# A four-decoder chain for 64 sequences: setup loads in two groups from two issuing engines, block-diagonal weights built on chip, event counters set by GpSimd

## Chip, cores and metric

One core of one Trainium2 chip. The metric is the device time of one launch in microseconds (us); lower is better.

## What is computed

Four transformer decoder layers with cross-attention run one after the other on x (64 sequences x 128 positions x 128 channels, float32) and a context of 64 x 77 x 128. Layer 0 is the one whose weights the change rebuilds: its three projections are one 8x8 matrix each, used by all 16 heads.

```python
v = value.reshape(B, -1, 16, 8) @ wv      # wv, wk, wq: 8x8
k = key.reshape(B, -1, 16, 8) @ wk
q = query.reshape(B, -1, 16, 8) @ wq
...
x = layernorm(attention + query, g1, beta1)
ff = relu(x @ w_ff1 + b_ff1) @ w_ff2 + b_ff2
return layernorm(ff + x, g2, beta2)
```

Layer 1 has self- and cross-attention with heads of 8 and rotary tables, layer 2 grouped-query attention with heads of 64 and a gated feed-forward, layer 3 self- and cross-attention with heads of 32. Every weight and bias is read once from HBM.

## The kernel before

**Tiling.** One sequence is one tile: 128 positions on 128 partitions. Four sequences are in flight, each in a context c = 0 to 3 with its own buffers. A loop over 16 groups of four is software pipelined: `START` (line 43) gives each step of a sequence a time on each engine, `woven` (line 126) sorts the steps into one order per engine, and `turns` (line 471) writes that order three times: a first turn in which steps of not yet existing sequences are skipped, a hardware loop of 15 turns (`Fori(1, ITERS)`), and a last turn that drains. SyncE has its own loop for input loads and output stores.

**Counters.** Each engine tells the others of its progress by semaphores, 22 kinds of events (`EVENTS`) for each of four contexts. As skipped steps never happen, all 88 start at twice their count a turn. TensorE sets them at lines 613 to 615. In its first turn TensorE still has to increment the PSUM bank semaphores of the steps it skips (`skip`, line 629; the increment is at 634).

**Setup.** SyncE issues the list `once_loads` (lines 510 to 534; issued at 566), 51 DMAs: output projections `Wo`, layer 1's `W1s` and `W1c`, layer 3's `W5`, layer 2's `W2q`, `W2k`, `W2v`, then `W4`, `Wgate`, `host` (identity, causal mask and rotary tables), the feed-forward weights `Wup` and `Wdown`, ten broadcast `rows` and three `mlp_bias`. Then it waits for GpSimd's memsets (`cleared`: W0, part of t1.probs, and each context's c_in and keys_in; lines 1048 to 1052) and issues `cleared_loads` (line 569), 70 DMAs: 22 vectors into the cleared t1.probs, and 48 blocks of 8x8 into the diagonal of `W0`, 16 for each of wq, wk and wv. The input loads of the first four sequences follow, five each (lines 573 to 578).

All of the other four engines wait for every one of these 121 loads:

```python
ALL_IN = 16 * (len(once_loads) + len(cleared_loads))
...
pe.wait_ge(weights_in, ALL_IN)
```

TensorE does so at line 602, ScalarE at 958, GpSimd at 1057, VectorE at 1105. Then VectorE clears its buffers (1106 to 1119), makes constants from the identity (1120 to 1128), spreads the rotary tables (1130) and permutes halves of vectors and weights (1137 to 1145), and says `shapes_set`. TensorE turns the tables (605 to 609), ScalarE evacuates them (960 to 962, `tables_set`), VectorE makes the row of summed biases (1148 to 1152, `consts_set`). TensorE waits for both, sets the counters, and starts on the first turn; its first product of real input is the transpose at line 643.

Of the kernel before, what the change touches and what calls it, by code (L numbers as in the profile page):

```python
# [288 lines left out]
def build(nc, ins, consts, out):  # L289
    nc.disable_value_cache = True  # L290
    ctx = ExitStack()
    with ctx:
# [6 lines left out]
        w_in = {n[:2] + n[8:] if n[0] == "L" else n: ap for n, ap in ins.items()}  # L299

        W0 = sb("W0", [128, 3, 128])
        W1s = sb("W1s", [128, 3, 128])
        W1c = sb("W1c", [128, 3, 128])
        W2q = sb("W2q", [128, 1024])
# [92 lines left out]
            cs.append(t)  # L397
        pairs = [ctx.enter_context(nc.psum_tensor(f"pair{b}", [128, 1024], F32)) for b in range(NBANK // 2)]

        weights_in = sem("weights_in")  # L400
        cleared = sem("cleared")
        dve_step = sem("dve_step")
# [102 lines left out]
        def k_heads(c, a):  # L505
# [4 lines left out]
        once_loads = [(Wo[a][:, 0, :] if n == 1 else Wo[a][:, :, :], blocks(name, n)) for a, (n, name) in enumerate(  # L510
            ((1, "L0_w_out"), (1, "L1_sa_wo"), (1, "L1_ca_wo"), (8, "L2_Wo"), (4, "L3_w_out1"), (4, "L3_w_out2")))]
        for w, names in ((W1s, ["L1_sa_wq", "L1_sa_wk", "L1_sa_wv"]), (W1c, ["L1_ca_wq", "L1_ca_wk", "L1_ca_wv"])):
            for i, n in enumerate(names):
                once_loads.append((w[:, i, :], w_in[n]))
        for i, n in enumerate(("L3_w_q", "L3_w_k", "L3_w_v")):
            once_loads.append((W5[:, 512 * i:512 * i + 512], w_in[n]))
        for half in range(2):

            for j in range(4):
                once_loads.append((W2q[:, 512 * half:512 * half + 512].rearrange("p (m j d) -> p m j d", m=4, j=4)[:, :, j, :],  # L520
                                   w_in["L2_Wq"][:, 256 * j:256 * j + 256].rearrange(
                                       "p (m s d) -> p m s d", m=4, s=2)[:, :, half, :]))
            once_loads.append((W2k[:, 128 * half:128 * half + 128].rearrange("p (j d) -> p j d", j=4),
                               w_in["L2_Wk"].rearrange("p (j s d) -> p j s d", j=4, s=2)[:, :, half, :]))
        once_loads += [(W2v[:, :], w_in["L2_Wv"]), (W4[:, :], w_in["L3_w_qkv"]),
                       (Wgate[:, :], w_in["L2_Wgate"]), (host[:, :], consts)]
        for n, (u, d) in enumerate((("L0_w_ff1", "L0_w_ff2"), ("L1_fc1_w", "L1_fc2_w"), ("L2_Wup", "L2_Wdown"),
                                    ("L3_w_ff1", "L3_w_ff2"))):
            once_loads += [(Wup[n][:, :], w_in[u]), (Wdown[n][:, :, :], blocks(d, 4))]
        for i, n in enumerate(ROWS):  # L530
            once_loads.append((rows[:, i, :], w_in[n].rearrange("(o n) -> o n", o=1).broadcast_to([128, 128])))
        for i, n in enumerate(MLP_BIAS):
            if n:
                once_loads.append((mlp_bias[:, i, :], w_in[n].rearrange("(m p) -> p m", p=128)))


        t0, t1 = cs[0], cs[1]
# [12 lines left out]
        for i, n in enumerate(("L1_sa_bv", "L1_ca_bv")):  # L550
            k = SUMMED.index(OUT_BIAS[1 + i])
            for x in range(2):
                cleared_loads.append((v_bias[:, i, 2 * k + x:2 * k + x + 1], w_in[n].rearrange("(p o) -> p o", o=1)))
        for i, n in enumerate(("L0_wq", "L0_wk", "L0_wv")):
            for h in range(NH):
                cleared_loads.append((W0[8 * h:8 * h + 8, i, 8 * h:8 * h + 8], w_in[n]))
        ALL_IN = 16 * (len(once_loads) + len(cleared_loads))
        N_LOADS = 5

        ctx.enter_context(nc.allow_non_contiguous_dma(reason="vectors, once, and the key mask"))  # L560
# [1 line left out]

        @block.sync
        def _(sp):
            for dst, src in once_loads:
                sp.dma_start(dst, src).then_inc(weights_in, 16)
            sp.wait_ge(cleared, 2 + 2 * NC)
            for dst, src in cleared_loads:
                sp.dma_start(dst, src).then_inc(weights_in, 16)

            def load(c, b):
                t = cs[c]
                sp.dma_start(t.x_in[:, :], w_in["x"][b]).then_inc(loaded[c], 16)
                sp.dma_start(t.c_in[0:SK, :], w_in["ctx_1024"][b]).then_inc(loaded[c], 16)
                sp.dma_start(t.mask_in[:, :], w_in["mask_Bx1xSxS2_ff0"][b, 0]).then_inc(loaded[c], 16)
                sp.dma_start(t.keys_in[:, 0:SK],
                             w_in["mask_Bx1x1xS2_if1"][b, 0].broadcast_to([128, SK])).then_inc(loaded[c], 16)
                sp.dma_start(t.key_in[0:SK, :],
                             w_in["mask_Bx1x1xS2_if1"][b, 0].rearrange("o k -> k o")).then_inc(loaded[c], 16)

            for c in range(NC):
                load(c, c)
            for c in range(NC):
                sp.sem_inc(stored[c], 16)
            with sp.Fori(0, ITERS - 1) as it:
# [12 lines left out]

        @block.tensor
        def _(pe):  # L600
            now = Turn()
            pe.wait_ge(weights_in, ALL_IN)
            pe.wait_ge(shapes_set, 1)
            for i in range(len(ROPE)):
                pe.transpose(pairs[0][:, 128 * i:128 * i + 128], rope_rows[:, i, :], ident)
# [4 lines left out]
            mm.then_inc(shapes_turned, 1)  # L610
            pe.wait_ge(tables_set, 1)
            pe.wait_ge(consts_set, 1)
            for c in range(NC):
                for event in EVENTS:
                    pe.sem_inc(ev[event][c], 2 * PER[event])
            taken = [[] for _ in range(NBANK)]

            def take(c, name):
# [282 lines left out]
                pe.transpose(at_bank(c, "copy", 128), cs[c].x[:, :], ident).then_inc(filled(c, "copy"), 1)  # L901

            def up(c, n):
                pe.wait_ge(feat_ready[c], now.nth("feat_ready", (1, 5, 7, 9)[n]))
                for name, W in ((f"up{n}", Wup[n]),) if n != 2 else (("gate2", Wgate), ("up2", Wup[2])):
                    take(c, name)
                    for m in range(4):
                        mm = pe.matmul(at_bank(c, name, 128, 128 * m), W[:, 128 * m:128 * m + 128], cs[c].hT[:, :],  # L908
                                       start=True, stop=True, skip_group_check=True)
                    mm.then_inc(filled(c, name), 1)  # L910
# [44 lines left out]
        @block.scalar  # L955
        def _(act):
            now = Turn()
            act.wait_ge(weights_in, ALL_IN)
            act.wait_ge(shapes_turned, 1)
            act.activation(rope[:, :, :].rearrange("p a n -> p (a n)"), pairs[0][:, 0:128 * len(ROPE)], ACT.Identity)  # L960
            act.activation(cols[:, 0:len(COLS)], pairs[1][:, 512:512 + len(COLS)], ACT.Identity)
# [46 lines left out]
            def up(c, n):  # L1008
                t = cs[c]
                if n == 2:  # L1010
                    wait_filled(act, now, c, "gate2")
                    act.activation(t.gate, bank(c, "gate2")[:, :], ACT.Silu).then_inc(act_hidden[c], 1)
                    return
                wait_filled(act, now, c, f"up{n}")
                for m in range(4):
                    act.activation(t.hid[:, 128 * m:128 * m + 128], bank(c, f"up{n}")[:, 128 * m:128 * m + 128],  # L1016
                                   ACT.Relu if n == 0 else ACT.Gelu_apprx_tanh,
                                   bias=mlp_bias[:, n, m:m + 1]).then_inc(act_hidden[c], 1)
# [26 lines left out]
        @block.gpsimd  # L1045
        def _(pool):
            now = Turn()
            pool.memset(W0[:, :, :], 0.0).then_inc(cleared, 1)
            pool.memset(t1.probs[:, 0:640], 0.0).then_inc(cleared, 1)
            for c in range(NC):  # L1050
                pool.memset(cs[c].c_in[:, :], 0.0).then_inc(cleared, 1)
# [2 lines left out]
            for eps, at in small.items():  # L1054
                pool.memset(at, eps).then_inc(pool_step, 1)
            pool.wait_ge(pool_step, 1 + len(small))
            pool.wait_ge(weights_in, ALL_IN)

            def run(st, c):

# [17 lines left out]
        def _(dve):  # L1078
# [23 lines left out]
                    now.before += now.steps - first * DVE_STEPS  # L1102
                    now.steps, now.each_turn = 0, DVE_STEPS

            dve.wait_ge(weights_in, ALL_IN)
            for c in range(NC):
                t = cs[c]
                step(dve.memset(t.mask8[:, :], 0.0))
# [317 lines left out]
```

## Time and profile before

| | us |
|---|---|
| median of 3 runs | 5118.6 |
| lowest, highest | 5108.72, 5135.41 |
| the profiled execution's own time | 5121.2 |
| its span, first to last instruction | 5119.0 |
| TensorE busy | 4412.9 (86%) |
| VectorE busy | 3483.0 (68%) |
| ScalarE busy | 2081.3 (41%) |
| GpSimd busy | 530.6 (10%) |

The span is what the rows of the trace are measured in; times in rows count from its start. PE is TensorE's matmuls, PEld its weight loads, DVE is VectorE, ACT ScalarE, POOL GpSimd, SP SyncE. A q behind an engine's name is its sequencer: SPq rows are DMAs being issued, and their length is the time of issue, not of the transfer. Increments of semaphores are not counted as busy time of an engine.

### The profile page before, as it was taken

What the parts mean: (1) busy time and instruction counts of PE and PEld (TensorE: products, weight loads), DVE (VectorE), ACT (ScalarE), POOL (GpSimd) and SP (SyncE); (2) the same over time, 40 slices, a digit from 0 to 9 for tenths busy, and PEclk for the clock granted to TensorE, in tenths of its full rate; (3) what the DMA queues carried; (4) which work ended last, traced back from release to release, by engine and by line L of the source; (5) the groups of instructions that cost most, each with busy time, mean ns of one, the idle gap of its engine ahead of it and who ended that gap; (6) DMA issues with size and microseconds to landing.
All of it is one profiled execution on the core that took longest, in us unless ns stands there. A gap on an engine that the chain in (4) does not pass through costs nothing.

```text
span 5119.0 us, 174823 instructions
## 1 busy us (share of the span) xinstructions
PE 4412.9 (86%) x65933; PEld 3604.9 (70%) x65933; DVE 3483.0 (68%) x9980; ACT 2081.3 (41%) x3970; POOL 530.6 (10%) x1425
## 2 busy tenths in 40 slices
PE   1788888888888888898898888889888888889885
PEld 1677777777777777777777777777777777777774
DVE  1377667677677767777777766767767776777763
ACT  0234434444444444444444443443444444444441
POOL 0011011011011101101111101101101110110100
PEclk9799999999999999999999999999999999999996
DMA  2000000000000000000000000000000000000000
GB/s 65 3 5 3 9 4 4 8 3 9 3 8 5 3 9 3 9 3 8 5 3 9 3 9 3 3 9 3 9 3 8 5 3 9 3 9 3 3 3 2
DMA packets 65751, 34.98 MB, mean 7 GB/s; under 512 B 35640, under 2 KB 63761, under 8 KB 64913
## 3 DMA queue, kind: packets, MB, share of 16 engines
q1 hardware_dynamic: 64912, 23.29, 2.1%
q8 instruction: 589, 9.65, 0.8%
q14 instruction: 250, 2.04, 0.1%
HBM read 19.07 MB, written 4.19 MB: 5 GB/s over the span
## 4 chain that ended last, share of the span: by engine, by line
PE 61%; issue 15%; DVE 15%; ACT 6%; DVEq 1%; SPq 1%; ACTq 0%; POOL 0%; PEldq 0%; DMA 0%; POOLq 0%
PE pair L742 9%; PE pair L812 7%; PE pair L782 5%; PE pair L872 5%; PE pair L848 5%; PE pair L727 4%; PE pair L908 4%; ACT probs L985 3%; DVE nmax L1265 3%; PE pair L695 3%; PE pair L769 3%; PE pair L776 2%; PE pair L792 2%; PE pair L896 2%; PE pair L750 2%
## 5 line engine op out<-in xcount | busy, mean ns | idle before, releaser
L1265 DVE TENSOR_REDUCE nmax<-pair 128x8 f32<-128x616 f32 (+1 forms) x768 | 686.7, 936 | 301.3 <-PE pair L742 298.3
L985 ACT ACTIVATE probs<-pair 77x1024 f32<-77x1024 f32 (+1 forms) x640 | 617.5, 1016 | 89.6 <-PE pair L792 87.5
L742 PE MATMUL pair<-kT,qT 32*128 32x77 f32 (+1 forms) x9728 | 465.5, 323 | 139.6 <-DVE qT L1294 131.3
L969 ACT ACTIVATE nmT<-pair 128x128 fp32r<-128x128 f32 x384 | 99.2, 276 | 1009.8 <-PE pair L750 1009.6
L742 PEld LDWEIGHTS pair<-kT,qT 32*128 32x128 f32 x9728 | 315.7, 191 | 215.9 <-issue 200.8
L782 PE MATMUL pair<-qT,kT 32*77 32x128 f32 (+1 forms) x10240 | 371.3, 282 | 55.0 <-issue 45.5
L1073 POOL TENSOR_TENSOR rstd<-var,minus_half 128x1 f32<-128x1 f32 x704 | 393.6, 559 | 55.2
L782 PEld LDWEIGHTS pair<-qT,kT 32*77 32x77 f32 (+1 forms) x10240 | 302.8, 162 | 130.1 <-issue 124.1
L1071 POOL TENSOR_TENSOR var<-mv,eps_cols 128x1 f32<-128x1 f32 x512 | 100.4, 196 | 2817.5 <-DVE mv L1319 2817.4
L969 ACT ACTIVATE v<-pair 77x128 f32<-77x128 f32 (+4 forms) x384 | 150.9, 393 | 533.0 <-PE pair L674 533.0
L1302 DVE RECIPROCAL rsum<-pair 128x8 f32<-128x8 f32 x128 | 26.6, 208 | 471.5 <-PE pair L848 471.5
L812 PE MATMUL pair<-probs,v 77*32 77x128 f32 (+1 forms) x6144 | 318.3, 279 | 5.8 <-ACT probs L985 4.7
L812 PE MATMUL pair<-probs,ones 77*32 77x128 f32 (+1 forms) x6144 | 313.8, 276 | 0.0
L1016 ACT ACTIVATE probs<-pair,mlp_bias 128x128 f32<-128x128 f32 x768 | 218.9, 368 | 223.1 <-PE pair L908 222.3
L872 PE MATMUL pair<-Wdown,probs 128*128 128x128 f32 x2048 | 295.4, 290 | 0.0
L848 PE MATMUL pair<-v,probs 77*128 77x130 f32 x2048 | 249.0, 279 | 39.2 <-ACT probs L985 39.2
L908 PE MATMUL pair<-hT,Wup 128*128 128x128 f32 x2048 | 275.4, 278 | 0.9 <-ACT hT L969 0.9
L848 PEld LDWEIGHTS pair<-v,probs 77*128 77x128 f32 x2048 | 237.0, 191 | 47.8 <-ACT probs L985 47.7
L872 PEld LDWEIGHTS pair<-Wdown,probs 128*128 128x128 f32 x2048 | 264.3, 202 | 2.7
L1282 DVE RECIPROCAL qT<-pair 128x128 f32<-128x128 f32 x192 | 183.9, 958 | 113.0 <-PE pair L812 106.0
L985 ACT ACT_TABLE_LOAD x190 | 243.8, 1283 | 28.6 <-PE pair L792 20.6
L908 PEld LDWEIGHTS pair<-hT,Wup 128*128 128x128 f32 x2048 | 253.7, 195 | 2.1 <-ACT hT L969 1.7
(198 smaller groups left out, 9282.5 us busy)
## 6 DMA issues: line engine op xcount, KB each, us to landing
x_in<-in_x SPq DMA_DIRECT2D x64, 64.0 KB
out<-y SPq DMA_DIRECT2D x64, 64.0 KB, 1.5
c_in<-in_ctx SPq DMA_DIRECT2D x64, 38.5 KB
mask_in<-in_mask_Bx1xSxS_ff SPq DMA_DIRECT2D x64, 38.5 KB
keys_in<-in_mask_Bx1x1xS_if SPq DMA_DIRECT2D x64, 38.5 KB
key_in<-in_mask_Bx1x1xS_if SPq DMA_DIRECT2D x64, 0.3 KB
W<-in_L_xattn_w_qkv SPq DMA_DIRECT2D x1, 768.0 KB
Wo<-in_L_xattn_Wo SPq DMA_DIRECT2D x1, 512.0 KB
```

The lines of the kernel that those rows point to most:

```text
L727: pe.matmul(bank(c, f"s{a}_{j // 2}", j % 2)[:, 0:4 * nke].rearrange("q (h k) -> q h k", h=4), ident_r[:, :], bias[:, 0:nke].unsqueeze(1). ...
L742: mm = pe.matmul(dst, qT, kT, start=not bs and s == 0, stop=s == halves - 1, skip_group_check=True)
L782: pe.matmul(dst(j, p), kT, qT, start=(p == 0 and not bs), stop=False, skip_group_check=True)
L812: mm = pe.matmul(bank(c, name)[32 * g:32 * g + 32, 128 * part:128 * part + 128], ones8[0:nk, p, :] if part else v[0:nk, 32 * h:32 * h + 32 ...
L848: mm = pe.matmul(at_bank(c, name, 130, 65 * i, b).rearrange("q (r d) -> q r d", r=2), t.probs[0:nk, at[h]:at[h] + 128], v[0:nk, vh:vh + 65 ...
L872: mm = pe.matmul(at_bank(c, name, 128), lhsT, rhs, start=(i == 0 and not bias), stop=(i == len(pairs_) - 1), skip_group_check=True)
L908: mm = pe.matmul(at_bank(c, name, 128, 128 * m), W[:, 128 * m:128 * m + 128], cs[c].hT[:, :], start=True, stop=True, skip_group_check=True)
L969: act.activation(dst, src, ACT.Identity, scale=scale, bias=bias).then_inc(event[c], 1)
L985: act.activation(t.probs[0:nk, 1024 * u:1024 * u + 1024], both_banks(c, name)[0:nk, :], ACT.Exp, bias=t.key_bias[0:nk, :] if a == 0 else 0 ...
L1016: act.activation(t.hid[:, 128 * m:128 * m + 128], bank(c, f"up{n}")[:, 128 * m:128 * m + 128], ACT.Relu if n == 0 else ACT.Gelu_apprx_tanh ...
L1073: pool.tensor_tensor(t.rstd[:, :], t.var[:, :], minus_half[:, :], ALU.pow).then_inc(rstd_ready[c], 1)
L1265: dve.tensor_reduce(t.nmax[:, 8 * u:8 * u + 8].rearrange("p (j h) -> p j h", j=2), src, AX.X, ALU.max, negate=True).then_inc(score_read[c], 1)
```

## The change

- `once_loads` is parted. `first_loads`, 13 DMAs: `host`, three new `W0_rep` loads, the three 128x128 output projections, and the six of `W1s` and `W1c`. `late_loads`, 40 DMAs: the rest in order of use.
- SyncE issues `first_loads`, waits for the cleared inputs, issues the 20 input loads, then every second late load.
- ScalarE issues `cleared_loads` (now 22) once they may land, then the other 20 late loads, and only then waits for the first group.
- The 48 block loads go. An 8x8 weight is read into `W0_rep`, repeated down the partitions, and VectorE multiplies it with `block8`, a mask summed from the identity, into `W0`. GpSimd's memset of W0 goes too.
- `first_in` counts the first group and the cleared loads (35 DMAs), `weights_in` the late ones. TensorE, ScalarE and VectorE wait for `first_in` in setup, VectorE after its memsets; GpSimd waits for neither. The late ones are waited for in the first and last turn, outside the hardware loop: VectorE before context 0's apply of norm 1, TensorE and ScalarE at context 0's first feed-forward.
- The 88 counters are set by GpSimd, behind its memsets, instead of by TensorE.

```diff
+        first_loads = [(host[:, :], consts)] + [
+            (W0_rep[:, i, :], w_in[n].unsqueeze(0).broadcast_to([NH, 8, 8]))
+            for i, n in enumerate(("L0_wq", "L0_wk", "L0_wv"))] + wo_loads[0:3] + qkv_loads
+        late_loads = []
...
-        for i, n in enumerate(("L0_wq", "L0_wk", "L0_wv")):
-            for h in range(NH):
-                cleared_loads.append((W0[8 * h:8 * h + 8, i, 8 * h:8 * h + 8], w_in[n]))
-        ALL_IN = 16 * (len(once_loads) + len(cleared_loads))
+        FIRST_IN = 16 * (len(first_loads) + len(cleared_loads))
+        LATE_IN = 16 * len(late_loads)
...
         def _(sp):
-            for dst, src in once_loads:
-                sp.dma_start(dst, src).then_inc(weights_in, 16)
-            sp.wait_ge(cleared, 2 + 2 * NC)
-            for dst, src in cleared_loads:
-                sp.dma_start(dst, src).then_inc(weights_in, 16)
+            for dst, src in first_loads:
+                sp.dma_start(dst, src).then_inc(first_in, 16)
+            sp.wait_ge(cleared, 1 + 2 * NC)
...
             for c in range(NC):
                 load(c, c)
+            for dst, src in late_loads[0::2]:
+                sp.dma_start(dst, src).then_inc(weights_in, 16)
...
         def _(pe):
-            pe.wait_ge(weights_in, ALL_IN)
+            pe.wait_ge(first_in, FIRST_IN)
...
             pe.wait_ge(consts_set, 1)
-            for c in range(NC):
-                for event in EVENTS:
-                    pe.sem_inc(ev[event][c], 2 * PER[event])
...
             def up(c, n):
+                if (c, n) == (0, 0) and isinstance(now.it, int):
+
+                    pe.wait_ge(weights_in, LATE_IN)
...
         def _(act):
             now = Turn()
-            act.wait_ge(weights_in, ALL_IN)
+            act.wait_ge(cleared, 1 + 2 * NC)
+            for dst, src in cleared_loads:
+                act.dma_start(dst, src).then_inc(first_in, 16)
+            for dst, src in late_loads[1::2]:
+                act.dma_start(dst, src).then_inc(weights_in, 16)
+            act.wait_ge(first_in, FIRST_IN)
             act.wait_ge(shapes_turned, 1)
...
+                if (c, n) == (0, 0) and isinstance(now.it, int):
+                    act.wait_ge(weights_in, LATE_IN)
...
         def _(pool):
             now = Turn()
-            pool.memset(W0[:, :, :], 0.0).then_inc(cleared, 1)
...
-            pool.wait_ge(weights_in, ALL_IN)
+            for c in range(NC):
+                for event in EVENTS:
+                    pool.sem_inc(ev[event][c], 2 * PER[event])
...
-            dve.wait_ge(weights_in, ALL_IN)
             for c in range(NC):
                 t = cs[c]
                 step(dve.memset(t.mask8[:, :], 0.0))
...
+            dve.wait_ge(first_in, FIRST_IN)
             step(dve.tensor_copy(ident_r[:, :], ident))
+            step(dve.tensor_reduce(block8[:, :], ident.rearrange("r (h e) -> r h e", h=NH), AX.X, ALU.add))
...
             settle()
+            for i in range(3):
+                step(dve.tensor_tensor(W0[:, i, :].rearrange("p (h d) -> p h d", h=NH),
+                                       W0_rep[:, i, :].unsqueeze(1).broadcast_to([128, NH, 8]),
+                                       block8[:, :].unsqueeze(2).broadcast_to([128, NH, 8]), ALU.mult))
...
             def apply(c, n):
+                if (c, n) == (0, 1) and isinstance(now.it, int):
+                    dve.wait_ge(weights_in, LATE_IN)
                 dve.wait_ge(rstd_ready[c], now.nth("rstd_ready", n))
```

The late loads in order: four `rows` of layer 0, three `mlp_bias`, `Wup` and `Wdown` of layers 0 and 1, `W2k` (2), `W2v`, `W2q` (8), layer 2's `Wo`, `Wgate`, `Wup`, `Wdown`, `W4`, layer 3's first `Wo`, `W5` (3), its second `Wo`, six `rows`, layer 3's `Wup` and `Wdown`.

## Rows read from the trace of the kernel before

**Rows 1.** Windows, setup: length; PE, PEld, DVE, ACT, POOL busy (x); clock; DMA share; GB/s.

```profile
0.00:29.00 29.00, 0.00 (x0) 0.00 (x0) 0.00 (x0) 0.00 (x0) 2.30 (x17) 1.00 0.88 240
29.00:38.00 9.00, 0.00 (x0) 0.00 (x0) 0.00 (x0) 0.00 (x0) 0.00 (x0) 1.00 0.26 35
38.00:55.00 17.00, 0.00 (x0) 0.00 (x0) 0.00 (x0) 0.00 (x0) 0.00 (x0) 1.00 0.03 1
55.00:66.00 11.00, 0.10 (x1) 0.13 (x2) 9.26 (x55) 0.00 (x0) 0.00 (x0) 1.00 0.29 67
```

**Rows 2.** Timeline: start us, length us, engine, line, operation; the first transpose of input.

```profile
88.47 0.45 PE L643 MATMUL pair<-host,x_in 128*128 128x128 f32 x1 [19.56 <-issue]
```

**Rows 3.** Timeline, SyncE's once-loads.

```profile
0.76 0.41 SPq L566 DMA_DIRECT2D Wo<-in_L_xattn_w_out  x1
...
3.80 1.04 SPq L566 DMA_DIRECT2D W1s<-in_L_xattn_sa_wq  x1
4.89 0.43 SPq L566 DMA_DIRECT2D W1s<-in_L_xattn_sa_wk  x1
5.36 0.43 SPq L566 DMA_DIRECT2D W1s<-in_L_xattn_sa_wv  x1
...
15.66 0.43 SPq L566 DMA_DIRECT2D W<-in_L_xattn_w_qkv  x1
```

**Rows 4.** Timeline, SyncE's cleared loads and first and last input load.

```profile
29.17 1.72 SPq L569 DMA_DIRECT2D probs<-in_L_xattn_ln_g  x1
30.94 0.23 SPq L569 DMA_DIRECT2D probs<-in_L_xattn_ln_b  x1
...
37.77 6.23 SPq L569 DMA_DIRECT2D W<-in_L_xattn_wq  x16
...
54.86 0.35 SPq L573 DMA_DIRECT2D x_in<-in_x  x1
...
62.73 0.38 SPq L578 DMA_DIRECT2D key_in<-in_mask_Bx1x1xS_if  x1
```

**Rows 5.** Timeline, VectorE: first memset, first constant.

```profile
55.87 0.12 DVE L1108 MEMSET mask<- 128x78 f32 x1 [55.87 <-DMA W<-in_L_xattn_wv]
...
62.80 0.23 DVE L1120 CAST ident_r<-host 128x128 fp32r<-128x128 f32 x1
```

**Rows 6.** Timeline, end of setup on TensorE, VectorE and ScalarE.

```profile
65.90 1.73 PE L605 MATMUL pair<-host,probs 128*128 128x128 f32 x7 [65.90 <-DVEq L1146]
...
68.95 0.29 DVE L1148 TENSOR_TENSOR probs<-pair,probs 128x128 f32<-128x128 f32 x1 [3.25 <-PE pair L609]
69.00 1.28 ACT L960 ACT_TABLE_LOAD   x1 [69.00 <-PE pair L609]
```

**Rows 7.** Increments by TensorE's sequencer (lines 615, 634), and VectorE's spreading multiply.

```profile
L615 PEldq EVENT_SEMAPHORE  x88: 51/51/51, 71.4 to 84.7; - x88
L634 PEldq EVENT_SEMAPHORE  x23: 51/51/51, 84.9 to 88.2; - x23
...
91.85 0.48 DVE L1185 TENSOR_TENSOR kT<-pair,head 128x308 f32<-128x308 f32 x1 [20.21 <-PE pair L655]
```

**Rows 8.** Timeline, GpSimd's memsets of W0 and the last counted one.

```profile
0.75 0.42 POOL L1048 MEMSET W<- 128x384 f32 x1 [0.29 <-POOLq L1413]
...
2.57 0.16 POOL L1052 MEMSET keys_in<- 128x78 int32 x1
```

**Rows 9.** Timeline, VectorE's first instruction that reads a late load.

```profile
114.04 0.35 DVE L1332 SCALAR_TENSOR_TENSOR xn<-x,mv,rows 128x128 f32<-128x128 f32 x1 [0.94 <-POOL rstd L1073]
```

**Rows 10.** Windows: first turn with filling, 14 turns of the loop, two single turns.

```profile
89.00:646.00 557.00, 464.60 (x6517) 376.11 (x6517) 338.67 (x964) 201.75 (x399) 54.40 (x146) 0.93 0.02 5
646.00:4908.00 4262.00, 3800.21 (x57681) 3106.63 (x57680) 3036.15 (x8680) 1819.79 (x3473) 462.42 (x1233) 0.99 0.03 6
1869.00:2170.00 301.00, 267.49 (x4120) 218.37 (x4118) 216.35 (x618) 129.71 (x248) 32.87 (x88) 1.00 0.02 6
3076.00:3384.00 308.00, 275.43 (x4120) 225.80 (x4120) 216.65 (x618) 129.95 (x248) 32.78 (x88) 0.97 0.03 6
```

More of the change, by code:

```diff
@@ L301, in build @@
         W0 = sb("W0", [128, 3, 128])
+        W0_rep = sb("W0_rep", [128, 3, 8])
+        block8 = sb("block8", [128, NH])
         W1s = sb("W1s", [128, 3, 128])
@@ L398, in build @@
         pairs = [ctx.enter_context(nc.psum_tensor(f"pair{b}", [128, 1024], F32)) for b in range(NBANK // 2)]
+        first_in = sem("first_in")
         weights_in = sem("weights_in")
@@ L508, in k_heads @@
             return cs[c].kT[:, 0:128 * n].rearrange("p (m k) -> p m k", m=n)
-        once_loads = [(Wo[a][:, 0, :] if n == 1 else Wo[a][:, :, :], blocks(name, n)) for a, (n, name) in enumerate(
+        wo_loads = [(Wo[a][:, 0, :] if n == 1 else Wo[a][:, :, :], blocks(name, n)) for a, (n, name) in enumerate(
             ((1, "L0_w_out"), (1, "L1_sa_wo"), (1, "L1_ca_wo"), (8, "L2_Wo"), (4, "L3_w_out1"), (4, "L3_w_out2")))]
+        qkv_loads = []
         for w, names in ((W1s, ["L1_sa_wq", "L1_sa_wk", "L1_sa_wv"]), (W1c, ["L1_ca_wq", "L1_ca_wk", "L1_ca_wv"])):
@@ L513, in build @@
             for i, n in enumerate(names):
-                once_loads.append((w[:, i, :], w_in[n]))
-        for i, n in enumerate(("L3_w_q", "L3_w_k", "L3_w_v")):
-            once_loads.append((W5[:, 512 * i:512 * i + 512], w_in[n]))
+                qkv_loads.append((w[:, i, :], w_in[n]))
+        first_loads = [(host[:, :], consts)] + [
+            (W0_rep[:, i, :], w_in[n].unsqueeze(0).broadcast_to([NH, 8, 8]))
+            for i, n in enumerate(("L0_wq", "L0_wk", "L0_wv"))] + wo_loads[0:3] + qkv_loads
@@ new lines, in build @@
+        late_loads = []
+        for i, n in enumerate(ROWS[0:4]):
+            late_loads.append((rows[:, i, :], w_in[n].rearrange("(o n) -> o n", o=1).broadcast_to([128, 128])))
+        for i, n in enumerate(MLP_BIAS):
+            if n:
+                late_loads.append((mlp_bias[:, i, :], w_in[n].rearrange("(m p) -> p m", p=128)))
+        late_loads += [(Wup[0][:, :], w_in["L0_w_ff1"]), (Wdown[0][:, :, :], blocks("L0_w_ff2", 4))]
+        late_loads += [(Wup[1][:, :], w_in["L1_fc1_w"]), (Wdown[1][:, :, :], blocks("L1_fc2_w", 4))]
@@ L517, in build @@
+        for half in range(2):
+            late_loads.append((W2k[:, 128 * half:128 * half + 128].rearrange("p (j d) -> p j d", j=4),
+                               w_in["L2_Wk"].rearrange("p (j s d) -> p j s d", j=4, s=2)[:, :, half, :]))
+        late_loads.append((W2v[:, :], w_in["L2_Wv"]))
         for half in range(2):
             for j in range(4):
-                once_loads.append((W2q[:, 512 * half:512 * half + 512].rearrange("p (m j d) -> p m j d", m=4, j=4)[:, :, j, :],
+                late_loads.append((W2q[:, 512 * half:512 * half + 512].rearrange("p (m j d) -> p m j d", m=4, j=4)[:, :, j, :],
@@ L521, in build @@
                                    w_in["L2_Wq"][:, 256 * j:256 * j + 256].rearrange(
                                        "p (m s d) -> p m s d", m=4, s=2)[:, :, half, :]))
[L523 to L526, printed above, removed]
@@ L527, in build @@
-        for n, (u, d) in enumerate((("L0_w_ff1", "L0_w_ff2"), ("L1_fc1_w", "L1_fc2_w"), ("L2_Wup", "L2_Wdown"),
-                                    ("L3_w_ff1", "L3_w_ff2"))):
-            once_loads += [(Wup[n][:, :], w_in[u]), (Wdown[n][:, :, :], blocks(d, 4))]
+        late_loads += [wo_loads[3], (Wgate[:, :], w_in["L2_Wgate"]), (Wup[2][:, :], w_in["L2_Wup"]),
+                       (Wdown[2][:, :, :], blocks("L2_Wdown", 4)), (W4[:, :], w_in["L3_w_qkv"]), wo_loads[4]]
+        for i, n in enumerate(("L3_w_q", "L3_w_k", "L3_w_v")):
+            late_loads.append((W5[:, 512 * i:512 * i + 512], w_in[n]))
@@ L530, in build @@
+        late_loads.append(wo_loads[5])
         for i, n in enumerate(ROWS):
[L531 to L534, printed above, removed]
+            if i >= 4:
+                late_loads.append((rows[:, i, :], w_in[n].rearrange("(o n) -> o n", o=1).broadcast_to([128, 128])))
+        late_loads += [(Wup[3][:, :], w_in["L3_w_ff1"]), (Wdown[3][:, :, :], blocks("L3_w_ff2", 4))]
```

## The prediction

> **What bounds the kernel now.** I began with the windows over the first 89 us, because every edit acts there or can only be reached from there [rows 1]. TensorE does nothing until 66 us, and its first transpose of real input starts at 88.47 us [rows 2]. From there to the end of the span lie 5119.0 - 88.5 = 5030.5 us, which the change leaves alone. So the question is what sets 88.47, and the chain of waits gives the order.
>
> SyncE issues 51 once-loads from 0.76 us until the first cleared load at 29.17 [rows 3, 4]. The DMA engines have a share of 0.88 in those 29 us [rows 1]. From 38 to 55 us it is 0.03: SyncE is issuing 48 blocks of 8x8 floats, from 37.77 to 54.8 us, some 0.35 each [rows 1, 4]. So data limits the first stretch and issue the second. The inputs follow at 54.86, and VectorE, which waits for all loads, starts at 55.87 [rows 5]: landing takes 1.05 us. VectorE clears buffers until 62.80 (6.93 us) and builds shapes until TensorE starts at 65.90 (3.10 us) [rows 5, 6]. TensorE turns tables until ScalarE starts at 69.00 (3.10 us); ScalarE loads a table and evacuates until about 71.4 (2.4 us) [rows 6]. Then TensorE's sequencer sets 88 counters, from 71.4 until its first skipped step at 84.9: 13.5 us, 0.153 each; 23 skip increments and one wait follow, and the transpose comes 3.6 us after 84.9 [rows 2, 7].
>
> **The change part by part.** I rebuild this path with the new order.
>
> SyncE, first group: 13 loads at the 0.475 us pitch of undisturbed ones (4.89 to 5.36) [rows 3] end at 0.76 + 6.2 = 6.9 us. Its wait for GpSimd is over by then: the memsets end at 2.73, and dropping that of W0 takes 0.4 off or a little less, so 2.4 us [rows 8]. The 20 input loads of four contexts took 54.86 to 63.11 us, 8.25 in all [rows 4], so they end at 15.2.
>
> ScalarE, new work: 22 small loads. Their pitch on SyncE was (37.77 - 30.94)/21 = 0.325 us [rows 4], the held first one left out; no row shows ScalarE issuing, so I take SyncE's pitch. 2.4 + 7.2 = 9.6 us; with the landing the first group is complete at 10.7.
>
> VectorE: its memsets no longer wait; 6.93 us from 0.76 end at 7.7, hidden behind the loads. The three 128x128 multiplies that build W0 cost 0.29 us each by the nearest plain multiply or 0.48 by the spread of a 128x308 one, and the extra reduce no more than such a multiply [rows 6, 7]: 1.2 us for both parts, between 0.5 and 1.9. TensorE then starts at 10.7 + 3.1 + 1.2 = 15.0 and is done at 18.1. The 48 block loads (17 us of issue) are gone, replaced by three loads already counted.
>
> ScalarE again, and this is the term that decides: before it may evacuate at 18.1 it must issue 20 of the 40 late loads. Unheld, at 0.5 us each (0.475 for a plain one; (29.17 - 0.76)/51 = 0.56 for the mixed list with its holds), it is free at 19.6. But SyncE's queue was held when much was outstanding: the seventh load took 1.04 us to issue and the 52nd 1.72, where their like take 0.43 and 0.23 [rows 3, 4]. Data work at full share until 38 us was 29x0.88 + 9x0.26 = 27.9 us [rows 1]. Of it the ten big loads now in the first group (808 KB at the 240 GB/s of those 29 us) make 3.4 us, so the late loads hold about 25 us (24.5), ScalarE's half 12.5. Between 9.6 and 15.2 us ScalarE's queue has the DMA engines but for the inputs (11x0.29 = 3.2 us of work [rows 1], some 2.2 of it here): 3.4 us done. The other 9.1 us run at half speed beside SyncE's half, since one queue alone already nearly filled the engines. At the end of the issue some 2.3 us of work may still be queued, as after 29 us before [rows 1]. So 15.2 + 2x(9.1 - 2.3) = 28.8; I take 29. The bounds are 19.6 (never held) and 15.2 + 18.2 = 33.4 (held until its data are through).
>
> The Trainium skill, "DMA: Bandwidth & Descriptors", section "Queues, rings and completion order", gives SyncE and ScalarE a ring each on the same 16 DMA engines, which alternate between them. By that rule the halving holds and the sum keeps its 29; were ScalarE's ring served alone, it would be about 22 and the time some 7 us shorter. This trace has loads on one queue only and can't show it.
>
> Then ScalarE's 2.4 us: 31.4. TensorE's 88 increments are gone (-13.5 us). GpSimd does them from about 2.8 us; no row has its price, and at TensorE's 0.153 they end at 16.3. They matter only above (31.4 - 2.8)/88 = 0.32 us each, so they cost nothing here, though without the ScalarE hold they would need to stay under 0.22. The skipped steps stay (3.6 us), and they need those counters. First transpose: 31.4 + 0.1 + 3.6 = 35.1 us instead of 88.5.
>
> Late waits: VectorE's gate precedes the apply whose first instruction with a late row ran at 114.04, 25.6 us after the first transpose; TensorE's and ScalarE's stand at the feed-forward that reads this apply's result [rows 9]. They would fall at 35.1 + 25.6 = 60.7 us and later. Late data, 25 us plus 3.2 of inputs from 9.6 us, are through by some 40 us, or 45 if less dense. Cost zero, with 15 to 20 us of cover. If it went, all of VectorE's queue would stand behind that wait, microsecond for microsecond. In the drained last turn the same waits are long satisfied; the loop has none.
>
> **Sum.** The profiled execution took 5121.2 us with a span of 5119.0. Minus 88.5 - 35.1 = 53.4 gives 5067.8. That execution lies 2.6 over the median of 5118.6, so for a median I say 5065.
>
> **The rivals.**
>
> *ScalarE is not held* (its queue takes its 20 loads as fast as they come). For: the mean issue of the 51 loads, holds and all, took 0.56 us against 0.475 for an unheld one [rows 3], and ScalarE carries only half the late loads. Against: those holds came at one queue's pace and now two feed the same engines. 19.6 + 6.1 = 25.7 us, time 5121.2 - 62.8 - 2.6 = 5056.
>
> *The two issuers take turns.* If a load being issued by one engine keeps the other from issuing, 22 small loads each stand behind one of SyncE's: 2.4 + 22x(0.325+0.45) = 19.4, then 20x(0.5+0.5) gives 39.5; first transpose 45.6, time 5121.2 - 42.9 - 2.6 = 5076. For it: SyncE's issue of one plain load lasts 0.43 us at 64 KB and at 768 KB [rows 3], so something works that long whatever the data. Against: nothing in this trace, as one engine issued. The Trainium skill, "Perfetto Trace Analysis", section "Per-instruction lifecycle: what the profiler-reported window actually captures", says that the descriptor generator is shared by two sequencers and locked while one uses it, which is this rival.
>
> *The gain is given back.* The fill or loop runs slower for another reason, or a late load comes 50 us later than I think. 5093 to 5144 us. Nothing in the rows speaks for it.
>
> *Slower: the granted clock in the loop.* A turn took 301 us with the clock at 2.4 GHz throughout (1.00) and 308 where part fell to 1.2 GHz (mean 0.97); 14 turns took 4262 us, 304.4 each [rows 10]. That is 2.3 us for each 0.01. If starting 53 us sooner left the loop at a mean of 0.95, 14 x 8.4 = 118 us are lost: 5183. It breaks even at 3.8 us a turn (0.97) and is slower by over 0.5% from 5.6 us (0.96). For: the filling stretch from 89 to 646 us had 0.93. Against: the setup had 1.00 and TensorE was idle there, the 14 turns together had 0.99, and the loop's instructions don't change.
>
> **Chances.** Forecast 0.50 (5065), not held 0.16, turns taken 0.24, given back 0.06, clock 0.04. Differences under about 0.5% (26 us) can't be told from none. The first three are all faster by over 0.5%: 0.90, and a mild case of the last two adds 0.02; 0.05 within; 0.03 slower. The range takes the two neighbours, 5056 to 5076, and the spread of the three runs (-10, +17): 5046 to 5092, which leaves out little more than the last two cases.
>
> **What would show it.** Right: first transpose of x_in at 33 to 39 us; VectorE's memsets from 0.8 us; ScalarE's last late issue at 27 to 33 us with some issues over 1 us, its table load right behind; no counter increments on TensorE; first gated apply not idle on a DMA; 5030 us from the first transpose to the end. Wrong: ScalarE waiting for TensorE at its table load (the hold is overpriced), issues on SyncE and ScalarE that never overlap (the lock), an idle stretch of VectorE ahead of the gated apply, or a loop turn whose mean isn't near 304.

## The result, and the profile after

The kernel after the change takes 5098.89 us (median of 6 runs, 5087.87 to 5111.93) where the kernel before, run beside it, takes 5128.1 (5108.72 to 5136.98). The ratio is 0.9946, 95% interval 0.992 to 0.9971: 29 us less, where the forecast had 53. The profiled execution took 5111.93 us, the longest of the six, and its span is 5109.7.

The setup came out better than forecast. Timeline of its landmarks in the kernel after, with the columns of [rows 2, 3]:

```profile
2.41 0.64 ACTq L974 DMA_DIRECT2D probs<-in_L_xattn_ln_g  x1
...
4.69 0.57 ACTq L974 DMA_DIRECT2D probs<-in_L_xattn_ln_w  x2
...
4.84 0.43 SPq L580 DMA_DIRECT2D W1s<-in_L_xattn_sa_wq  x1
...
13.62 1.44 SPq L588 DMA_DIRECT2D keys_in<-in_mask_Bx1x1xS_if  x1
14.08 4.40 ACTq L976 DMA_DIRECT2D W2q<-in_L_xattn_Wq  x4
...
24.63 0.46 ACTq L976 DMA_DIRECT2D Wdown<-in_L_xattn_w_ff  x1
```

```profile
12.93 0.23 DVE L1142 CAST ident_r<-host 128x128 fp32r<-128x128 f32 x1 [5.08 <-DMA probs<-in_L_xattn_ca_bv]
...
15.04 0.70 DVE L1164 TENSOR_TENSOR W<-W_rep,block 128x128 f32<-128x128 f32 x3
...
16.83 1.73 PE L619 MATMUL pair<-host,probs 128*128 128x128 f32 x7 [16.83 <-DVEq L1173]
...
19.87 0.29 DVE L1175 TENSOR_TENSOR probs<-pair,probs 128x128 f32<-128x128 f32 x1 [3.25 <-PE pair L623]
...
25.18 1.28 ACT L979 ACT_TABLE_LOAD   x1 [25.18 <-issue]
...
31.21 0.45 PE L654 MATMUL pair<-host,x_in 128*128 128x128 f32 x1 [11.37 <-issue]
```

The first transpose of input stands at 31.21 us instead of 88.47 [rows 2]: 57.3 us gained. Read the first block of rows for overlap: ScalarE issues two small loads from 4.69 to 5.26 us, and SyncE issues a large one from 4.84 to 5.27, through them. In the second, the releaser in brackets at VectorE's first cast is the last small load, so the first group decides, complete at 12.9. ScalarE's table load has TensorE done since 19.8 and waits for "issue": its own late loads.

The loss is in the loop. Windows (length; PE, PEld, DVE, ACT, POOL busy; clock; DMA share; GB/s) of the kernel after: from first transpose to the first back edge of TensorE's loop, the 14 turns that follow, two single turns of them, and the last turn:

```profile
31.00:592.00 561.00, 467.53 (x6509) 378.47 (x6512) 337.85 (x959) 201.55 (x398) 53.87 (x144) 0.92 0.04 10
592.00:4899.00 4307.00, 3829.63 (x57694) 3129.29 (x57691) 3035.75 (x8685) 1823.66 (x3474) 463.14 (x1235) 0.98 0.02 6
1205.80:1516.40 310.60, 277.29 (x4121) 226.92 (x4121) 216.95 (x621) 130.17 (x249) 33.04 (x88) 0.97 0.02 6
2131.50:2435.20 303.70, 269.83 (x4121) 219.92 (x4122) 216.60 (x622) 130.24 (x249) 33.06 (x89) 0.99 0.03 6
4899.00:5109.70 210.70, 144.71 (x1727) 119.18 (x1725) 97.17 (x276) 57.56 (x96) 11.49 (x31) 0.76 0.01 2
```

Fourteen turns took 4307 us against 4262 [rows 10], 307.6 each against 304.4, with the same instructions (x57694 and x57681 matmuls). The sum closes: setup -57.3, filling stretch 560.8 - 557.5 = +3.3, 14 turns +45.0, last turn -0.3, together -9.3, the difference of the two spans (5109.7 and 5119.0). The edges of the windows are rounded, so two neighbouring terms can be off by a microsecond.

Where in a turn? Compare how each engine leaves TensorE's back edge. Before, one turn's timeline, back edge at 2170.4:

```profile
2174.32 0.32 PE L896 MATMUL pair<-host,x 128*128 128x128 f32 x1 [2.05 <-issue]
...
2175.20 1.08 PE L826 MATMUL pair<-probs,ones 128*32 128x128 f32 x32
...
2176.09 1.06 PE L833 MATMUL pair<-probs,v 128*32 128x128 f32 x32
```

After, the same place, back edge at 2131.5:

```profile
2135.30 0.32 PE L907 MATMUL pair<-host,x 128*128 128x128 f32 x1 [1.90 <-issue]
...
2136.39 1.50 PE L837 MATMUL pair<-probs,ones 128*32 128x128 f32 x29
2138.34 0.42 PE L837 MATMUL pair<-probs,ones 128*32 128x128 f32 x2 [0.45 <-issue]
...
2138.57 1.99 PE L844 MATMUL pair<-probs,v 128*32 128x128 f32 x29
```

Both have a stop of some 2 us behind the back edge. Only the kernel after has a second one, inside a run of 32 products that depend on nothing new: "issue", so no other engine and no data is waited for. The products there take longer too. Windows of the two places:

```profile
2135.25:2137.90 2.65, 2.15 (x31) 1.34 (x32) 2.35 (x3) 1.83 (x3) 0.00 (x0) 0.81 0.05 12
2137.90:2138.30 0.40, 0.00 (x0) 0.00 (x0) 0.37 (x2) 0.19 (x1) 0.00 (x0) 0.50 0.00 0
2138.30:2141.00 2.70, 2.65 (x39) 2.36 (x39) 1.20 (x2) 0.00 (x0) 0.00 (x0) 0.63 0.03 6
```

```profile
2174.30:2180.00 5.70, 5.45 (x90) 4.69 (x94) 5.51 (x9) 3.16 (x7) 0.00 (x0) 1.00 0.02 4
```

The granted clock is at 1.2 GHz (0.50) for part of the stretch after, and at 2.4 GHz (1.00) throughout before; ahead of the fall TensorE had stood still for its first stop. In the 12 us behind a back edge the records have it at 1.2 GHz in 14 of 14 turns after and in 7 of 14 before.

What the second stop and the slow products add up to is in the groups by line and shape over the 14 turns (busy, mean ns, then idle before them and what ended it). After:

```profile
L907 PE MATMUL pair<-host,x 128*128 128x128 f32 x168 | 52.7, 314 | 59.8 <-issue 35.9 <-ACT probs L1037 23.9
```

```profile
L837 PE MATMUL pair<-probs,ones 128*32 128x128 f32 x1792 | 74.3, 292 | 68.1 <-ACT probs L1004 56.1 <-issue 11.0
```

Before:

```profile
L896 PE MATMUL pair<-host,x 128*128 128x128 f32 x168 | 52.7, 314 | 52.5 <-issue 29.0 <-ACT probs L1016 23.6
```

```profile
L826 PE MATMUL pair<-probs,ones 128*32 128x128 f32 x1792 | 64.5, 287 | 56.6 <-ACT probs L985 56.0
```

The second stop is the 11.0 us of "issue" that the `ones` products have only after the change (0.8 us a turn); the first stop grew from 29.0 to 35.9 (0.5 a turn). The clock in the 12 us behind the back edge was low for 5.0 us a turn against 1.7; by the line through the single turns of each trace a microsecond at 1.2 GHz costs about 0.4, so 1.3 a turn. Elsewhere in the turn it was low for 7.2 against 5.9 us, 0.5 more. Together 3.1 of the 3.2 us.

### The profile page after: what moved, and what is told of

Read it like the earlier page. It is cut to its first block, busy times and chain, and to the rows that moved or that the text cites. A ratio compares the mean times of both kernels' runs of the same rounds, so it can differ in the third digit from the quotient of the medians.

```text
span 5109.7 us, 174783 instructions
## 1 busy us (share of the span) xinstructions
PE 4444.9 (87%) x65933; PEld 3629.7 (71%) x65933; DVE 3482.6 (68%) x9984; ACT 2085.1 (41%) x3970; POOL 530.4 (10%) x1424
## 3 DMA queue, kind: packets, MB, share of 16 engines
q8 instruction: 593, 9.72, 0.8%
## 4 chain that ended last, share of the span: by engine, by line
PE 63%; issue 15%; DVE 14%; ACT 6%; DVEq 1%; ACTq 0%; POOL 0%; DMA 0%; POOLq 0%
PE pair L753 9%; PE pair L823 7%; PE pair L883 6%; PE pair L793 6%; PE pair L859 5%; PE pair L738 4%; PE pair L922 4%; ACT probs L1004 3%; DVE nmax L1292 3%; PE pair L706 3%; PE pair L780 3%; PE pair L787 2%; PE pair L803 2%; PE pair L907 2%; PE pair L837 2%
```

## The experiments

**Theory, the place of the loop.** TensorE fetches its program in blocks. The page of the kernel after has a queue for it: 9.72 MB in 593 packets, 16.4 KB each.

```profile
q8 instruction: 593, 9.72, 0.8%
```

The Trainium skill, "Runtime: NRT & Kernel Launch", section "Instruction fetch mechanics", gives a block as 16 KiB or 256 instructions, and says that crossing from one to the next is mostly hidden while a taken branch whose target isn't held must first fetch it. The packets of this trace agree with the block (16.4 KB), and the first stop agrees with the stall behind a branch: in the kernel before it ends 1.6 to 1.8 us after the first packet has landed, in each of 14 turns, whether the landing is 2.0 or 2.6 us behind the edge. TensorE's loop, 9039 instructions in the compiled program (the trace has 9034 to 9042 records a turn), takes 37 or 38 packets of this queue a turn. The first fetch behind the back edge at 2131.5 starts 1.0 us after it and takes 1.2, and the next starts 4.25 us after it and has landed at 5.5. Packets of the instruction queues in the 8 us behind that back edge, in 40 slices of 0.2 us (q8 has two, q14 is another engine's):

```profile
DMA  0000050000100000000003100000000000000000
...
q8 instruction: 2, 0.03, 1.9%
q14 instruction: 4, 0.03, 1.3%
```

The change takes 88 increments out of TensorE's program ahead of the loop and adds one wait there, so the loop's first instruction is number 5247 instead of 5334 (the traces have 14251 and 14338 records of TensorE up to the first back edge, 87 apart). Where in its block the loop starts is not read from the program but from the stop: it comes some 72 instructions behind the loop's start, so 72 is taken as what is left of the block, and the other kernels' numbers follow by their shifts, modulo 256. If only 72 are left, TensorE runs dry before the second block has come; if 241 are left, it doesn't. **Rivals:** that the loop is slower because of the new order of the setup (counters ahead of their time, late loads, inputs earlier), or because TensorE started 57 us sooner (the clock).

The edits that move only the place add increments of a semaphore that nobody reads, at the head of TensorE's program, where it waits for the first group in any case:

```diff
+        spare = sem("spare")
...
         def _(pe):
             now = Turn()
+            for _ in range(87):
+                pe.sem_inc(spare, 1)
             pe.wait_ge(first_in, FIRST_IN)
```

All eleven runs, in five rounds each beside the kernel before (5117.16 us in the first four, 5114.99 in the next four, 5115.32 in the last three). "Left" is the instructions from the loop's start to the end of its block, "turn" the mean of 14 turns of the profiled execution, "stop" the turns among them with a second stop, "first" the first transpose of input:

| kernel | left | stop | turn us | first us | median us | ratio (95%) |
|---|---|---|---|---|---|---|
| before | 241 | 0 | 304.4 | 88.5 | | 1 |
| after | 72 | 13 | 307.6 | 31.2 | 5098.89 | 0.9946 (0.992 to 0.9971) |
| e1 after, 87 padding | 241 | 0 | 304.5 | 31.5 | 5062.75 | 0.9904 (0.9885 to 0.9922) |
| e2 before, 169 padding | 72 | 13 | 308.1 | 87.9 | 5158.91 | 1.0078 (1.0056 to 1.0099) |
| e3 after, TensorE sets counters | 241 | 0 | 305.3 | 45.1 | 5089.43 | 0.9947 (0.9927 to 0.9967) |
| e4 before, GpSimd sets counters | 72 | 14 | 307.6 | 74.2 | 5143.42 | 1.0058 (1.0043 to 1.0074) |
| e5 after, 44 padding | 28 | 14 | 307.5 | 31.8 | 5098.73 | 0.9967 (0.9946 to 0.9989) |
| e6 after, 178 padding | 150 | 0 | 303.0 | 37.3 | 5056.4 | 0.9884 (0.9856 to 0.9911) |
| e7 as e1, SyncE issues all late loads | 241 | 0 | 304.3 | 25.9 | 5051.81 | 0.9879 (0.9851 to 0.9908) |
| e8 as e1, ScalarE issues all late loads | 241 | 0 | 304.4 | 43.4 | 5069.6 | 0.9911 (0.9882 to 0.994) |
| e9 after, SyncE issues all late loads | 72 | 12 | 306.7 | 26.2 | 5087.69 | 0.9949 (0.9928 to 0.9969) |
| e10 as e9, 128 padding | 200 | 0 | 305.3 | 29.6 | 5057.93 | 0.9886 (0.9866 to 0.9907) |
| e11 as e9, 178 padding in two parts | 150 | 0 | 305.0 | 33.0 | 5059.85 | 0.9882 (0.986 to 0.9904) |

**e1: the change with the old place.**

> The changed kernel, with 87 increments of an unused semaphore at the head of TensorE's program, where TensorE waits for the first loads anyway. The loop's first instruction is then again where it was in the kernel before (instruction 5334 of TensorE's program instead of 5247). Place theory: the second stop of TensorE some 6 us behind each back edge goes, turns come back from 307.6 to some 304.4 us, and the kernel is about 55 us faster than the kernel before (ratio 0.989). Rival, early start or chance in the clock: the pad changes nothing, turns stay near 307 us and the gain stays at about 29 us (0.9945). First transpose near 31 us by both.

The windows of its 14 turns have their old length and clock, and the `ones` products their old idle time (no "issue"):

```profile
586.40:4848.70 4262.30, 3801.65 (x57681) 3108.28 (x57681) 3032.72 (x8681) 1819.16 (x3473) 462.61 (x1233) 0.99 0.02 6
```

```profile
L840 PE MATMUL pair<-probs,ones 128*32 128x128 f32 x1792 | 64.6, 288 | 57.6 <-ACT probs L1007 57.0
```

Everything that the change does is still in, and 87 instructions that compute nothing take 21 to 36 us off (0.42% by the ratios, or 5098.89 less 5062.75). Both rivals fall: the setup's order and the early start are here as well. The two kernels were not run side by side, and their intervals just touch (0.992 and 0.9922), so the turns and the next two runs carry the weight.

**e2: the old kernel with the new place.** The diff is the one above in the kernel before, with 169.

> The kernel before, with 169 increments of an unused semaphore at the head of TensorE's program, hidden in its 66 us of idle time. The loop's first instruction moves to 5503, which is 256 behind 5247, its place in the changed kernel. Nothing else changes. Place theory (places count modulo the 256 instructions of 64 bytes that one 16384 byte instruction fetch brings): the stop some 6 us behind the back edge appears, turns take 2 to 3 us more, and the kernel is 25 to 45 us slower than before (1.005 to 1.009). Rival: same as before.

```profile
L829 PE MATMUL pair<-probs,ones 128*32 128x128 f32 x1792 | 75.6, 296 | 66.2 <-ACT probs L988 54.6 <-issue 10.6
```

The kernel before becomes 0.78% slower, with the second stop (10.6 us of "issue") and turns of 308.1 us, though its setup is untouched: the padding ends long before the loads do.

**e3 and e4: the counters alone, either way.** e3 gives them back to TensorE in the kernel after, e4 gives them to GpSimd in the kernel before:

```diff
             pe.wait_ge(consts_set, 1)
-            for c in range(NC):
-                for event in EVENTS:
-                    pe.sem_inc(ev[event][c], 2 * PER[event])
...
             pool.wait_ge(pool_step, 1 + len(small))
+            for c in range(NC):
+                for event in EVENTS:
+                    pool.sem_inc(ev[event][c], 2 * PER[event])
```

> The changed kernel with one part undone: TensorE sets the 88 counters again, at the old place behind the setup. First transpose 13.4 us later than in the changed kernel, at about 44.6 us. Place theory: the loop starts at 5334 again, turns near 304.4 us, so in spite of the later start it is faster than the changed kernel: 44 us under before (0.9915). Rival: 13.4 us slower than the changed kernel, 16 us under before (0.997).

> The kernel before with one part of the change done alone: GpSimd sets the counters ahead of its wait for the loads. First transpose at about 75 us instead of 88.5. Place theory: the loop starts at 5247, turns take 2 to 3 us more, so it is 15 to 30 us slower than before (1.003 to 1.006) although it starts 13.4 us sooner. Rival: 13.4 us faster (0.997).

In e4 the first transpose comes 14.3 us sooner and the kernel is 0.58% slower: this part of the change, on its own, is a loss. In e3 it comes 13.9 us later than in the kernel after, and the time is the same as that kernel's (0.9947 and 0.9946). The profiled execution of e3 had no second stop and a span of 5083.7, 26 us under that of the kernel after; its median is 27 us over that of e1 with a start only 13.6 us later. By the ratios, e1's 0.9904 and those 13.6 us would give 0.9931, which its interval holds; the forecast of 0.9915 and its rival's 0.997 both lie outside. How much of this is noise stays open.

**e5 and e6: other places.**

> The changed kernel with 44 increments of an unused semaphore at the head of TensorE's program, hidden by its wait for loads. The loop starts at 5291. In the changed kernel the second stop came some 72 instructions behind the loop's start; if a place is what matters, it should now come some 28 behind it, that is 44 earlier, among the first products behind the transposes. Place theory: the stop stays, only earlier, and the time stays near that of the changed kernel (0.992 to 0.999 of before); instruction supply has had less time, so rather slower than faster. Rival, that any padding at the head helps (more delay for TensorE): as fast as the pad of 87 (0.9904).

> The changed kernel with 178 such increments: the loop starts at 5425, with some 150 instructions to the next boundary instead of 241 or 72. The increments take 27 us, 10 more than the loads hide, so the first transpose moves from 31 to about 36.5 us. If the stop depends on how many instructions are left before the boundary, 150 should be enough for the next block to arrive (it lands some 5.5 us behind the back edge): turns near 304.4 us, time 5 us over the pad of 87 (0.9915). If only the old place is good, turns near 307.6 and 0.997.

e5 is the sharpest sign. One turn of it, back edge at 2441.8:

```profile
2446.51 0.42 PE L840 MATMUL pair<-probs,ones 128*32 128x128 f32 x7
...
2448.40 1.65 PE L840 MATMUL pair<-probs,ones 128*32 128x128 f32 x25 [1.48 <-issue]
```

The stop now lies behind the 7th of the 32 products, where it lay behind the 29th. That is 22 products sooner, each a weight load and a matmul, so 44 instructions: the 44 of the padding. In these two turns it ends 6.6 us behind the back edge in e5 and 6.8 in the kernel after, though it begins 1.3 us sooner (5.1 us behind the edge against 6.4). So the instruction at which TensorE stops is set by the place, and the time at which it goes on is not.

The packets of the instruction queue tell what sets that time. The next block's packet, which starts 4.0 to 6.0 us behind the back edge, landed in e5 between 5.0 and 6.8 us behind it, from turn to turn, and the second stop ended 1.3 to 1.6 us after the landing in all 14 turns; in the kernel after the landings lie between 5.2 and 7.0 us and the stop ended 1.3 to 1.5 us behind them in all 13. In e2, e4 and e9 it is 1.2 to 1.6 us. The end of the stop follows the landing almost one for one (the correlation is 0.98 to 0.99 in each of the five kernels), so TensorE waits for this packet.

e6, with 150 left, has no second stop. Its turns of 303.0 us looked shorter than those with 241 left, and its ratio is below the 0.9915 expected, which lies just outside the interval.

**e7 and e8: who issues the late loads.** With the place restored, e7 moves all 40 to SyncE behind the inputs, e8 all 40 to ScalarE:

```diff
-            for dst, src in late_loads[0::2]:
+            for dst, src in late_loads:
                 sp.dma_start(dst, src).then_inc(weights_in, 16)
...
-            for dst, src in late_loads[1::2]:
-                act.dma_start(dst, src).then_inc(weights_in, 16)
```

> The pad of 87, and all 40 late loads issued by SyncE; ScalarE issues only the 22 small ones. In the changed kernel ScalarE's last issue ended at 25.1 us and TensorE had been done since 19.8, so by the hold theory the table load comes 5.3 us sooner, the first transpose at about 26 us, and the time is 5 us under the pad of 87 alone (0.9893). SyncE's issues end later, near 40 us; the first gated apply comes at about 51 us, so no new wait. Rival, ScalarE isn't what sets the start: first transpose stays at 31 us.

> The pad of 87, and all 40 late loads issued by ScalarE (the suspected hold doubled). Unheld at 0.5 us each they would end at 10.0 + 20 = 30 us and the first transpose would come at 36 us. With the hold of a full queue they end 2 to 3 us of work ahead of the last data, some 33 to 36 us, first transpose at 39 to 42 us, and the time is 8 to 11 us over the pad of 87 (0.992).

ScalarE's table load in e7, and in e8:

```profile
19.91 1.28 ACT L980 ACT_TABLE_LOAD   x1 [19.91 <-PE pair L626]
```

```profile
37.37 1.28 ACT L980 ACT_TABLE_LOAD   x1 [37.37 <-issue]
```

Unheld, ScalarE waits for TensorE; with 40 loads it is held until 37.4. So the 20 loads of the change cost the path 25.2 - 19.9 = 5.3 us. The first transposes (25.9, 31.5, 43.4) follow, that of e8 later than the 39 to 42 us expected; the medians follow in order, but the intervals overlap.

**e9 to e11: the best of both, and the place again.** e9 is e7 without its padding; e10 has 128; e11 has 100 at the head and 78 behind TensorE's first products.

> The kernel after the change, with SyncE issuing all 40 late loads and no padding: the loop starts where it does in the kernel after. Place theory: the first transpose of x_in comes at about 26 us as with 87 padding instructions, but the turns stay at 307.5 us with the second stop of TensorE behind each back edge, so that the ratio is 0.994 less 5.3 us, 0.993 (0.990 to 0.996). Rival (the long turns have to do with how the late loads are issued): turns of 304.4 us and 0.988.

> 128 padding increments and SyncE issuing all late loads; 200 instructions of the loop lie ahead of the next multiple of 256. Place theory: no second stop; turns between those with 241 left (304.4 us) and with 150 left (303.0 us). The 128 increments end at 19.6 us, which delays TensorE by 3 us, so the first transpose is at about 29 us. Ratio 0.985 to 0.989. Rival (87 is special because it restores the old place): a second stop and turns over 306 us.

> 178 padding increments, 100 at the head of TensorE's program (hidden until 15.3 us) and 78 behind its first products (12 us), with SyncE issuing all late loads; 150 instructions left as in the run with 178 at the head. Place theory: turns of 303.0 us, no second stop, first transpose at 31 to 33 us instead of 37.3, so 5 us under that run: ratio 0.9875. Rival (the short turns of that run were chance of one profile): turns of 304.4 us and a ratio of 0.989 to 0.990.

e9 shows the second stop in 12 of 14 turns: who issues late loads has nothing to do with it. Without padding the 5 us of the shorter setup can't be told apart in the ratio. e10 adds a place without a second stop, with turns of 305.3 us where 303.0 to 304.4 were expected. e11 has the place of e6 and turns of 305.0 us, so the 303.0 of e6 was luck of one profile: away from the back edge its clock was low for 2.4 us a turn, against 7.8 in e11 and 4.6 to 8.3 in the others without a second stop. That part of the clock's low time varies from one execution to the next and doesn't go with the place. Places with 150, 200 and 241 left can't be told apart by these runs; e7 has the lowest median (5051.81), and no interval separates it from e6, e10 and e11.

## Why the prediction was wrong

**The step that failed** is in its first paragraph: from the first transpose to the end lie 5030.5 us, "which the change leaves alone", repeated against the clock rival as "the loop's instructions don't change". The instructions don't; where they lie does. The removal of the 88 increments was priced at -13.5 us of setup and nothing else. It moved TensorE's loop by 87 instructions, and that costs 3.2 us in each of 14 turns of the profile: 45 us there, about 28 by the medians (57.3 gained less 29.2 found). With the old place (e1) the median is 5062.75, beside a forecast of 5065. That it is so near is partly luck: the setup gained 57.0 us there and not 53, and the ratio of 0.9904 makes 49 us of it (40 to 59 by its interval).

**The setup** was right in its mechanism. The first group was complete later than the 10.7 us said (12.9): ScalarE's 22 small loads ended at 10.1 instead of 9.6, and landing took 2.8 us, not 1.05. VectorE's new work was 0.7 us for three multiplies and 0.28 for the reduce. TensorE started at 16.8 instead of 15.0. Against that, ScalarE's hold was over-priced: free at 25.1, between the bounds of 19.6 and 33.4, where 29 was taken. Its queue was held (four W2q loads took 4.40 us), but the two terms of the hold were mis-sized. Half speed was taken beside SyncE's half; between 15 and 25 us ScalarE's queue moved 1.63 MB and SyncE's 0.55, as SyncE began its late loads at 18.1 us and not at 15.2. And 2.3 us of work, 0.55 MB at 240 GB/s, was taken as still queued at the end of the issue; 1.10 MB of ScalarE's 2.90 landed after 25.1. SyncE, which issued on to 36.5 us, bore the larger hold (6.02 us for four W2q loads). The rest of the path took 6.0 us, as said: 31.2 instead of 35.1.

**GpSimd's increments** cost nothing, as forecast; the trace has all 88, 0.083 us apiece, from 2.5 to 9.7 us, where 0.153 was assumed. **The late waits** cost nothing: the first gated instruction of VectorE runs 25.5 us behind the first transpose, as before, and waits for GpSimd alone:

```profile
56.70 0.35 DVE L1361 SCALAR_TENSOR_TENSOR xn<-x,mv,rows 128x128 f32<-128x128 f32 x1 [1.01 <-POOL rstd L1095]
```

**The rivals.** Two issuers taking turns is refuted: ScalarE's small loads ran at a pitch of 0.33 us in the mean, behind the first, beside SyncE's of 0.46 to 0.74, where taking turns for a whole issue would give 0.775. SyncE's 13 loads ended at 8.0 us instead of 6.9, so a small loss on its side isn't excluded. The rule of the Trainium skill, "Perfetto Trace Analysis", section "Per-instruction lifecycle: what the profiler-reported window actually captures", is that the generator is locked by one sequencer at a time. The same section of the Trainium skill counts the wait for the lock into the reported length, so rows of issue that overlap don't speak against the rule; what this trace refutes is a lock that lasts as long as the issue does. That ScalarE isn't held is refuted too (5.3 us). "The gain is given back" had 0.06 and is what happened in part: the time fell in its span of 5093 to 5144, with "nothing in the rows speaks for it". A row did, unread: the instruction queue of the page, and the stop of 2 us behind every back edge. The clock rival had the right place (the loop) and the sign of the effect, but not the cause: started as early, with the old place, the loop keeps its 0.99 (e1), and started late with the new one it has turns of 308.1 us (e2).

**What stays open.** The fall of the clock and the second stop come together: in the 12 us behind the back edge the clock is low in 12 to 14 of 14 turns of each kernel with 28 or 72 left, and in 6 to 10 of 14 of the others. The clock doesn't bring the stop, whose instruction is set by the place and whose end follows the packet. Whether the stop brings the fall isn't settled: the fall comes ahead of it in 11 of 13 turns of the kernel after, and behind its beginning in 10 of 14 of e5.

The padding moves the loop's end as well as its start, and nothing here moves one alone. With 72 left, the loop's last 7 instructions lie in a block of their own (9039 less 72 is 35 times 256 and 7). In 5 of the 14 turns of the kernel after, two packets start within 1.1 us behind the back edge instead of one, and the first stop takes 3.2 to 3.7 us in them against 1.8 to 2.4 in the other nine: most of the growth from 29.0 to 35.9. Such turns are 4 to 7 of 14 in each kernel with 72 left, one in e5 and none in the others. So part of the loss seems to belong to where the loop ends; no run tests it. The variation of the granted clock elsewhere in the turn and e3's median aren't explained, as said above.

## What to carry to other kernels

An edit ahead of a hardware loop moves the loop against the blocks in which its instructions are fetched, and on an engine that issues thousands of instructions a turn this can cost more than the edit saves; so compare the length of a turn before and after, not only the part that was edited, and look at the first 10 us behind the back edge for an idle time ended by "issue". If the turn has grown with the same instructions in it, pad the head of the engine's program, where it waits anyway, and see whether the length comes back. The padding has to fit into that wait: 178 increments put the first transpose 6 us later. A queue's issue isn't free to the engine that issues: give bulk loads to an engine with nothing else on its path.

## What was not expected of the hardware

- TensorE's loop stops for about 2 us behind each back edge whatever the place, and in nearly every turn a second time when 28 or 72 instructions are left in the block; at 150, 200 and 241 it doesn't. The threshold lies between 72 and 150 in this kernel.
- TensorE goes on 1.2 to 1.6 us after the packet of the next block has landed, in each of the 66 turns with a second stop.
- The second stop comes with the clock at 1.2 GHz behind nearly every back edge, and the two add about 3 us to a turn of 304.
- GpSimd's sequencer sets a semaphore in 0.083 us where TensorE's takes 0.153 [rows 7].
- Issues of SyncE and ScalarE overlap with little loss: small loads at a mean pitch of 0.33 us on ScalarE beside SyncE's, against 0.325 alone on SyncE [rows 4].
